# Mixture of experts: routing in two parts, products of tokens and weights by pairs of experts

**Profile.** One profiled execution on the slowest core, in us unless ns is written; L12 is line 12 of the kernel. 1 busy time (PEld: TensorE's weight loads), 2 busy tenths in 40 slices (PEclk: granted clock), 3 DMA queues, 4 the chain that ended last, 5 costly groups with the idle time before them and its releaser, 6 DMA issues. The chain is left out here.

```text
span 3756.8 us, 52174 instructions
## 1 busy us (share of the span) xinstructions
PE 2999.4 (80%) x18466; PEld 1440.6 (38%) x18467; DVE 2563.4 (68%) x4537; ACT 2123.2 (57%) x4316; POOL 681.2 (18%) x677
## 2 busy tenths in 40 slices
PE   4549999999999999965888888849996887671585
PEld 4324433433343344322333333323233764461453
DVE  3629999899999999966877778424442443393596
ACT  2129999899989889954565566613332230220342
POOL 0320111111111111212000000123441000105553
PEclk9979999999999999986899999969998898875898
DMA  2051111111211111112000000153324132370112
GB/s 51 1 129 24 23 23 32 34 23 29 49 34 23 23 34 23 23 31 82 9 7 14 11 10 7 38 116 73 74 63 113 41 67 53 90 167 18 35 31 62
DMA packets 125273, 168.25 MB, mean 45 GB/s; under 512 B 87993, under 2 KB 99642, under 8 KB 117074
## 3 DMA queue, kind: packets, MB, share of 16 engines
q1 hardware_dynamic: 110400, 153.63, 18.2%
q0 software_dynamic: 5248, 5.71, 0.6%
q10 hardware_dynamic: 9393, 5.88, 0.5%
HBM read 86.94 MB, written 40.19 MB: 34 GB/s over the span
## 5 line engine op out<-in xcount | busy, mean ns | idle before, releaser
L1131 DVE TENSOR_REDUCE att_NM<-att_ring 128x1 f32<-128x1024 f32 x1024 | 1183.2, 1219 | 101.9 <-PE att_ring L922 98.9
L999 ACT ACTIVATE att_ring<-att_ring,att_NM 128x1024 f32<-128x1024 f32 x1024 | 1114.0, 1088 | 115.3 <-DVE att_NM L1131 113.9
L920 PE MATMUL att_ring<-att_q,att_k 64*128 64x512 f32 x2048 | 1057.4, 626 | 66.7 <-ACT att_ring L999 35.5
L922 PE MATMUL att_ring<-att_q,att_k 64*128 64x512 f32 x2048 | 1057.5, 627 | 0.0
L920 PEld LDWEIGHTS att_ring<-att_q,att_k 64*128 64x128 f32 x2048 | 332.2, 187 | 686.1 <-ACT att_ring L999 479.5
L1677 DVE TENSOR_REDUCE gqa_NM<-gqa_ring 128x1 f32<-128x512 f32 (+3 forms) x640 | 350.7, 604 | 109.2 <-PE gqa_ring L1475 58.6
L1614 ACT ACTIVATE gqa_PT<-gqa_ring 128x512 f32<-128x512 f32 (+3 forms) x640 | 313.5, 542 | 158.9 <-PE gqa_ring L1498 94.2
L922 PEld LDWEIGHTS att_ring<-att_q,att_k 64*128 64x128 f32 x2048 | 332.0, 187 | 0.0
L2048 DVE TENSOR_TENSOR moe_hh<-moe_sg,moe_p 128x484 f32<-128x484 f32 x204 | 134.4, 659 | 200.1 <-ACT moe_sg L1985 200.1
L1475 PE MATMUL gqa_ring<-gqa_KS,gqa_QS 128*128 128x512 bf16 (+3 forms) x640 | 221.4, 377 | 50.9 <-ACT gqa_PT L1614 17.5
L1498 PE MATMUL gqa_ring<-gqa_QS,gqa_KS 128*128 128x512 bf16 (+3 forms) x640 | 223.2, 362 | 29.2 <-ACT gqa_PT L1614 20.4
(11 more groups left out here) (521 smaller groups left out, 4542.3 us busy)
## 6 DMA issues: line engine op xcount, KB each, us to landing
moe_xw<-route_weights SPq DMA_DIRECT2D x17, 968.0 KB, 7.2
att_k<-att_k SPq DMA_DIRECT2D x32, 512.2 KB, 7.1
att_q<-att_q SPq DMA_DIRECT2D x32, 512.2 KB, 7.8
n_T<-h SPq DMA_DIRECT2D x40, 192.0 KB, 4.2
by_freq<-stu_Yf SPq DMA_DIRECT2D x16, 320.0 KB
stu_YT<-by_freq SPq DMA_DIRECT2D x16, 320.0 KB, 5.4
moe_fs<-x_moe SPq DMA_DIRECT2D x4, 1028.5 KB, 10.5
sel_X<-in_x SPq DMA_DIRECT2D x4, 1024.0 KB
```

Source lines behind the costliest of these rows:

```text
L920: nc.tensor.matmul(to[0:TT, 0:512], lo[0:64, par, TT * t:TT * t + TT], mlo[0:64, par, CK * ck:CK * ck + 512], start=True, stop=True)
L922: nc.tensor.matmul(to[0:TT, 512:1024], hi[64:128, par, TT * t:TT * t + TT], mhi[64:128, par, CK * ck + 512:CK * ck + 1024], start=True, st ...
L999: nc.scalar.activation(to[0:TT, :], to[0:TT, :], ACT.Exp, bias=NM[0:TT, turn % 2, g, ck:ck + 1], accum_out=SS[0:TT, turn % 2, g, ck:ck + 1 ...
L1131: nc.vector.tensor_reduce(NM[0:TT, turn % 2, g, ck:ck + 1], slot("score", turn, n)[0:TT, :], AX.X, ALU.max, negate=True).then_inc(S["max_r ...
```

**Timings so far.**

- median of 3 runs (lowest to highest): 3755.28 us (3754.47 to 3757.45)
- the profiled execution, its span: 3758.54 us, 3756.8 us
- mean granted TensorE clock: 0.916
- the stage's first DMA issue, the start of its last GpSimd product: 2448.96 us, 2795.0 us
- PE busy, share of the span: 2999.4 us, 80%
- DVE, ACT, POOL busy: 2563.4, 2123.2, 681.2 us

**Computes.**

```python
flat = _rmsnorm(x, ln2_w).reshape(-1, Cx)
probs = jax.nn.softmax(flat @ router_w.T, axis=-1)
tp, ti = jax.lax.top_k(probs, TOPK)
tp = tp / (jnp.sum(tp, axis=-1, keepdims=True) + 1e-09)
weights = jnp.sum(tp[..., None] * jax.nn.one_hot(ti, NE, dtype=flat.dtype), axis=1)
out = jnp.zeros_like(flat)
for e in range(NE):
    hh = jax.nn.silu(flat @ w1[e].T) * (flat @ w3[e].T)
    out = out + weights[:, e:e + 1] * (hh @ w2[e].T)
return x + out.reshape(Bx, Tx, Cx)
```

**Modification.** The routing is cut in two. The first 16 tiles (four chunks) go through it ahead of the loop; the logits of the other 52 are made on TensorE before the loop, their VectorE steps stand one by one behind the products of the loop's first 20 steps, and their weights are transposed after step 32 and stored before chunk 4's weights are spread. All routing matmuls read the tokens from the lower 64 partitions. The loads are ordered anew (the lower half of the first four chunks first, only the used columns of the constants, `w2` by ScalarE's queue), and GpSimd multiplies two experts at a time; each triple of steps waits for its own pair. In the diff the inner steps of the routing that stay the same operations are left out.

```diff
--- before.py
+++ after.py
@@ -1773,7 +1773,10 @@
 
     E, NPAIR, NG = 8, 4, 12
     NT = MK * NCHUNK
-    HT = NT // 2
+    FIRST = 16
+    REST = NT - FIRST
+    COLS = (slice(0, MT * FIRST), slice(MT * FIRST, NTOT))
+    TURN_AT = 2 * NG + 8
     SD = MC // 2
     TAIL = 170 - 128
     with ExitStack() as ctx:
@@ -1804,19 +1807,25 @@
         p3 = r.ps("p3", [128, 3, 512])
         po = r.ps("po", [128, 2, 512])
 
-        names = ("loaded w_loaded fa_loaded fb_loaded zeroed w_turned w_out routed dch exp_in exp_out wt_ready wt_turned wt_out "
+        names = ("loaded w_loaded lo_loaded hi_loaded zeroed w_turned w_out routed dch exp_in exp_out wt_ready wt_turned wt_out "
                  "wd_stored xw_ready up1 up3 silu_done hid_ready down_done summed out_ready").split()
         S = {n: r.sem(n) for n in names}
         wb_loaded = [r.sem(f"wb_loaded{k}") for k in range(3)]
         hx_loaded = [r.sem(f"hx_loaded{k}") for k in range(2)]
         stored = [r.sem(f"stored{k}") for k in range(2)]
 
-        logits = lambda half: po[0:MT, half, 0:E * HT].rearrange("p (t e) -> p t e", e=E)
+        def logits(part):
+
+            return (po[0:MT, 0, 0:E * FIRST], p3[0:MT, 2, 0:E * REST])[part].rearrange("p (t e) -> p t e", e=E)
+
+        def turned(k):
+
+            return po[:, 1, 0:MT] if k == 0 else po[:, 1, MT * (k - 1):MT * k]
+
         hv = h_in.rearrange("d (c s t) -> c s d t", s=2, t=SD)
         xv = xp.rearrange("d (c s t) -> c s d t", s=2, t=SD)
         ov = h_out.rearrange("d (c s t) -> c s d t", s=2, t=SD)
         lo, hi = slice(0, 64), slice(64, 128)
-        half_cols = (slice(0, MT * HT), slice(MT * HT, NTOT))
 
         def gates_done(n):
 
@@ -1825,11 +1834,11 @@
         with nc.Block() as block:
             @block.sync
             def _(sp):
-                sp.dma_start(C[:, :], consts).then_inc(S["loaded"], 16)
+                sp.dma_start(fs[lo, COLS[0]], f[:, COLS[0]]).then_inc(S["lo_loaded"], 16)
+                sp.dma_start(C[:, 0:128], consts[:, 0:128]).then_inc(S["loaded"], 16)
                 for a in range(2):
                     sp.dma_start(rin[:, a, :], router_w).then_inc(S["loaded"], 16)
-                sp.dma_start(fs[lo, half_cols[0]], f[:, half_cols[0]]).then_inc(S["fa_loaded"], 16)
-                sp.dma_start(fs[hi, half_cols[1]], f[:, half_cols[1]]).then_inc(S["fa_loaded"], 16)
+                sp.dma_start(C[:, 128 * IOTA:128 * IOTA + 128], consts[:, 128 * IOTA:128 * IOTA + 128]).then_inc(S["loaded"], 16)
                 sp.wait_ge(S["zeroed"], 2)
                 for k, w in enumerate((w1, w3)):
                     wv = w.rearrange("(p two) h d -> two h p d", two=2)
@@ -1838,14 +1847,8 @@
                     sp.dma_start(in13[:, :, 2, cols], wv[1][0:128]).then_inc(S["w_loaded"], 16)
                     sp.dma_start(in13[0:TAIL, :, 1, cols], wv[0][128:170]).then_inc(S["w_loaded"], 16)
                     sp.dma_start(in13[64:64 + TAIL, :, 1, cols], wv[1][128:170]).then_inc(S["w_loaded"], 16)
...
+                sp.dma_start(fs[lo, COLS[1]], f[:, COLS[1]]).then_inc(S["lo_loaded"], 16)
+                sp.dma_start(fs[hi, COLS[0]], f[:, COLS[0]]).then_inc(S["hi_loaded"], 16)
 
                 def residual(i):
 
@@ -1862,18 +1865,23 @@
                     row = wd[MK * E * i:MK * E * (i + 1), :].rearrange("(a k e) j -> a k e j", a=1, e=E)
                     sp.dma_start(xw[hi, i % 3, :, :, :], row.to_broadcast((64, MK, E, MT))).then_inc(wb_loaded[i % 3], 16)
 
+                sp.wait_ge(S["wt_out"], 1)
+                sp.dma_start(wd[0:E * FIRST, :], wT[:, 0, :]).then_inc(S["wd_stored"], 16)
+                sp.wait_ge(S["wd_stored"], 16)
+                for i in range(3):
+                    spread(i)
                 for i in range(2):
                     residual(i)
-                sp.wait_ge(S["wt_out"], 2)
-                sp.dma_start(wd[0:512, :].rearrange("(b r) j -> r b j", b=4), wT[:, 0:4, :]).then_inc(S["wd_stored"], 16)
-                sp.dma_start(wd[512:544, :], wT[0:32, 4, :]).then_inc(S["wd_stored"], 16)
-                sp.wait_ge(S["wd_stored"], 32)
-                for i in range(3):
-                    spread(i)
+                sp.dma_start(fs[hi, COLS[1]], f[:, COLS[1]]).then_inc(S["hi_loaded"], 16)
                 for i in range(NCHUNK):
                     sp.wait_ge(S["out_ready"], i + 1)
                     for s, rows in enumerate((lo, hi)):
                         sp.dma_start(ov[i, s], out[rows, i % 2, :]).then_inc(stored[i % 2], 16)
+                    if i == 1:
+                        sp.wait_ge(S["wt_out"], 2)
+                        sp.dma_start(wd[128:512, :].rearrange("(b r) j -> r b j", b=3), wT[:, 1:4, :]).then_inc(S["wd_stored"], 16)
+                        sp.dma_start(wd[512:544, :], wT[0:32, 4, :]).then_inc(S["wd_stored"], 16)
+                        sp.wait_ge(S["wd_stored"], 48)
                     if i + 3 < NCHUNK:
                         spread(i + 3)
                     if i + 2 < NCHUNK:
@@ -1885,16 +1893,17 @@
             def _(pool):
                 nc.gpsimd.memset(in13[:, :, 1, :], 0.0).then_inc(S["zeroed"], 1)
                 nc.gpsimd.memset(in2[:, :, 1, :], 0.0).then_inc(S["zeroed"], 1)
-                pool.wait_ge(S["fa_loaded"], 32)
-                pool.wait_ge(S["fb_loaded"], 32)
                 for i in range(NCHUNK):
+                    pool.wait_ge(S["hi_loaded"], 16 if MC * (i + 1) <= MT * FIRST else 32)
                     pool.wait_ge(wb_loaded[i % 3], 16 * (i // 3 + 1))
                     if i > 0:
                         pool.wait_ge(S["summed"], i)
-                    x = fs[hi, MC * i:MC * i + MC].rearrange("p (k a j) -> p k a j", k=MK, a=1).to_broadcast((64, MK, E, MT))
-                    nc.gpsimd.tensor_tensor(xw[hi, i % 3, :, :, :], xw[hi, i % 3, :, :, :], x, ALU.mult).then_inc(S["xw_ready"], 1)
+                    x = fs[hi, MC * i:MC * i + MC].rearrange("p (k a j) -> p k a j", k=MK, a=1).to_broadcast((64, MK, 2, MT))
+                    for q in range(NPAIR):
+                        e = slice(2 * q, 2 * q + 2)
+                        nc.gpsimd.tensor_tensor(xw[hi, i % 3, :, e, :], xw[hi, i % 3, :, e, :], x, ALU.mult).then_inc(S["xw_ready"], 1)
                     pool.wait_ge(hx_loaded[i % 2], 64 * (i // 2 + 1))
-                    pool.wait_ge(S["xw_ready"], i + 1)
+                    pool.wait_ge(S["xw_ready"], NPAIR * (i + 1))
                     if i >= 2:
                         pool.wait_ge(S["out_ready"], i - 1)
                     nc.gpsimd.tensor_tensor(hs[:, i % 2, :], hx[:, i % 2, 0, :], hx[:, i % 2, 1, :], ALU.add).then_inc(S["summed"], 1)
@@ -1902,15 +1911,22 @@
             @block.tensor
             def _(pe):
 
-                pe.wait_ge(S["loaded"], 48)
+                pe.wait_ge(S["loaded"], 64)
                 nc.tensor.transpose(p3[:, 2, 0:E], rin[:, :, :].rearrange("e a d -> e (a d)"), C[0:E, 0:E]).then_inc(S["w_turned"], 1)
                 pe.wait_ge(S["w_out"], 1)
-                pe.wait_ge(S["fa_loaded"], 32)
-                for t in range(HT):
-                    for half, rows in enumerate((lo, hi)):
-                        T = HT * half + t
-                        nc.tensor.matmul(logits(half)[:, t, :], fs[rows, MT * T:MT * T + MT], RW[rows, :],
-                                         start=True, stop=True).then_inc(S["routed"], 1)
+                pe.wait_ge(S["lo_loaded"], 16)
+
+                def route(T):
+
+                    nc.tensor.matmul(logits(int(T >= FIRST))[:, T if T < FIRST else T - FIRST, :], fs[lo, MT * T:MT * T + MT], RW[lo, :], start=True, stop=True).then_inc(S["routed"], 1)
+
+                def turn_weights(k):
+
+                    m = min(128, E * NT - 128 * k)
+                    return nc.tensor.transpose(turned(k)[0:m, :], wt[:, 16 * k:16 * k + m // E, :].rearrange("p t e -> p (t e)"), C[0:MT, 0:MT])
+
+                for T in range(FIRST):
+                    route(T)
                 pe.wait_ge(S["w_loaded"], 16 * 16)
                 for g in range(NG):
                     ins = nc.tensor.transpose(p1[:, g // 4, 128 * (g % 4):128 * (g % 4) + 128], in13[:, g // 3, g % 3, :], C[:, 0:128])
@@ -1921,23 +1937,22 @@
                     if g in (3, 5):
                         ins.then_inc(S["w_turned"], 1)
                 pe.wait_ge(S["wt_ready"], 1)
-                for k in range(5):
-                    m = min(128, E * NT - 128 * k)
-                    ins = nc.tensor.transpose(po[0:m, k // 4, MT * (k % 4):MT * (k % 4) + MT],
-                                              wt[:, 16 * k:16 * k + m // E, :].rearrange("p t e -> p (t e)"), C[0:MT, 0:MT])
-                    if k >= 3:
-                        ins.then_inc(S["wt_turned"], 1)
+                turn_weights(0).then_inc(S["wt_turned"], 1)
+                pe.wait_ge(S["lo_loaded"], 32)
+                for T in range(FIRST, NT):
+                    route(T)
                 pe.wait_ge(S["w_out"], 6)
```

(143 more changed lines are left out.)

**Forecast.** The prediction took TensorE to bound the expert loop, its work unchanged, so the start counts: 25 us earlier, less about 1.3 us for four transposes inside it, 24 us saved, 3731 us, range 3721 to 3740.

**Effect.** Run time went down by 0.62%.

The changed kernel takes 3731.28 us (median of 4 runs, 3730.24 to 3733.31) against 3756.07 us before (4 runs, 3754.47 to 3757.45), 24.8 us less by the medians. The ratio on record is 0.9938, with a 95% interval from 0.9926 to 0.9950. The profiled execution took 3731.01 us, its span is 3729.1 us.

What follows compares the result with a forecast made beforehand.

Steps and rivals of the forecast that it cites:

- What would set the loop's start: Ahead of the expert loop: TensorE's routing of the other 52 tiles, to 2489.5, not GpSimd's path, possible at 2483.
- Its rival: Ahead of the loop: row halves not overlapping, 52 tiles take 10.7 us, product path sets start, near 3724; no chance given.
- The routing of the 52 tiles was to begin: Ahead of the loop: about 3.25 MB of loads stand before this routing, so it starts at 2468.
- The routing itself: TensorE ahead of the loop: 104 weight loads from the lower rows at 0.206 us each, 21.4 us.
- 25 was the term: Expert loop's start: 25 us earlier than in the kernel before.
- the term for the four transposes: TensorE inside the expert loop: four transposes of gate weights give back about 1.3 us.
- The vector steps fit beside the products.: VectorE in the expert loop: the later tiles' routing steps fit beside the products; no cost was given.
- The way to slower: Expert loop: vector steps delay products 13 us, chunk 4 waits 25 us more, about 3769 us; chance of slower 0.03.

**Why the prediction was right, and where its steps were off.**

**The main cause.** The mixture-of-experts stage is shorter by 20.7 us because its loop over the experts, which TensorE bounds at the same pace (320.2 us before, 322.2 after), starts 22.8 us earlier: 43.0 in place of 65.8 us after the stage's first load. Before, all 68 tiles went through the routing first and GpSimd then multiplied for all eight experts: the gate weights were done at 45.6 us, and GpSimd's first product at 65.6. In the changed kernel the first 16 tiles' weights are done at 20.7 us and GpSimd's first pair of experts at about 37, so that what is left ahead of the loop is TensorE's own list, done at 43.

Two runs weigh the parts. Products by pairs alone, on the kernel before, gave 4.7 us (3750.5). With the vector steps of the other 52 tiles put back ahead of the loop's VectorE products, the loop started as early (43.5), but was 24 us longer, and the time rose by 27.9 us, to 3759.2: the whole gain was gone. That rise is more than the steps' place alone, as they met GpSimd's products there and took 24.9 us in place of about 12 (an estimate: 20 steps of 0.59 us at most). What the new order of the loads gives by itself no run shows.

**What would set the loop's start.** The prediction said that TensorE's routing of the other 52 tiles would, since all of them read one row half and their weight loads stand in a queue, and not the way over gate weights and GpSimd. Its rival was that a load costs no more from one half than from two, 0.103 us, so that the 52 tiles take 10.7 us and GpSimd sets the start. The first held: GpSimd's first pair was ready near 2484 in the trace, the routing ended at 2490, and with the 52 tiles routed from both halves the 104 loads took 7.5 us in place of 18.1 (70 loads against 36 in the same 4 us, at clocks of 0.86 and 0.91), the loop started 4.3 us earlier, and TensorE then waited for GpSimd. The Trainium skill's "TensorEngine Tiling (Array Packing)", section "Key Properties", says that different tiles of the array can load weights and multiply in parallel; that run agrees.

**Two terms were mis-sized, against each other.** The routing of the 52 tiles was to begin 19 us after the stage's first load, by the bytes to be loaded; it began at 25.4 us. TensorE waited 7.77 us for the expert weights, until 21.1 us, and turning them (transposing them on TensorE, ahead of this routing) took another 4 us. The prediction had left the turning out of TensorE's order; it had taken TensorE as only waiting ahead of the loop. The routing itself was sized at 21.4 us, 0.206 us for each of 104 loads, and took 18.1: TensorE's granted clock stood at 0.51 from 2469 to 2473, was 0.91 over the 4 us from 2473 to 2477, right behind the turning of the weights, and then 0.50 again. The 4 us at 0.91 held 36 loads, the next 4 us 21; at 0.50 the size was right (45 loads in 9 us, 0.20 us each). Together the start came 22.8 us earlier, where 25 was the term.

**What the loop gives back.** 1.3 us was the term for the four transposes of gate weights inside the loop. They took 0.57 us of TensorE in the trace, but the loop is 2.0 us longer, and that is lost ahead of its first output, not at the transposes. TensorE's mean granted clock was 0.88 from the loop's start to that output, and 0.92 before the change, which makes up about half of the loss (an estimate: 28.80 us at 0.88 are 27.5 us at 0.92). The stage's gain is so 20.7 us where 24 were predicted. The measured 24.8 us came nearer than this, because the other 4 us come from outside the stage, from unchanged code whose length moves by as much from run to run: 398.0 to 402.2 us for the two stages behind it. That part of the agreement is chance.

**"The vector steps fit beside the products."** The prediction gave this without a price. It held to within the 2 us by which the loop is longer, but only because GpSimd's operations are short here. In the changed kernel 16 of the 20 steps took 0.59 us at most, and four took 1.52 to 2.44 us, as they waited for a GpSimd operation to end. With whole GpSimd products (7.7 us) in place of pairs (2.1 us) two steps took 5.09 and 7.00 us, the loop grew by 10.2 us and the time by 13.5, to 3744.8, with the same start. With whole products and the steps set 11 products later only one step was held up by GpSimd (5.60 us), and the loop was 3.3 us longer than the changed kernel's. The prediction took the pairs for a shorter wait ahead of the loop, about 6 us; for that wait they do nothing here, as the routing on TensorE ends later. Their worth in this kernel is that they let the vector steps in between.

**The way to slower.** The prediction named a way to a slower kernel: the vector steps delay the loop's products by 13 us, and the fifth chunk (chunk 4), whose gate weights are turned only inside the loop, waits another 25 us. Neither came: among the loop's waits no line has TensorE waiting for GpSimd, and GpSimd began chunk 4's product at 2556.69, 66.6 us into the loop, where TensorE comes to that chunk at about 76 us (an estimate: 48 of 204 steps in 322 us).

**What to carry to other kernels.**

When a chain ahead of a loop that one engine bounds is cut, list what the loop's own engine still has to do before it, in its program order and with the loads it waits for: here the engine's own list set the start, and not the chain that was shortened. Small matmuls with long weight loads belong in both row halves in turn (104 loads took 7.5 us so, and 18.1 us from one half). Before vector steps are put beside a loop, look at what GpSimd does there: how long one GpSimd operation is sets how long a VectorE step with two SBUF inputs can be held up.

**What the runs showed of the hardware that was not expected.**

- A VectorE step with two SBUF inputs that starts during a GpSimd multiply lasts until about 0.45 us after that ends, up to 7.00 us in place of 0.59, in the kernel with whole GpSimd products; reductions and the products with one input in PSUM kept their 0.58 and 0.66 us at the same time. GpSimd pays a little: with all the steps ahead of the loop's products four pairs took 9.16 us beside such steps, and 8.12 us without.
- TensorE's granted clock rose to 0.91 from 2473 to 2477, behind the transposes, and was 0.50 again from 2477 to 2490, while the weight loads went on without a pause: most of the routing ran at the lower level of 1.2 GHz.
